# A graph network on one core: edge pairs counted a tile ahead, and attention entered without transfers

## What was changed

In the first part the input x is loaded at the start on ScalarE's queue and not among the bases; the first five pairs are started between the last blocks of the bases; in RGCN0 each tile's products are interleaved with the pairs of the next tile, and VectorE's `low_part` and `self_term` come in another order among `heat` and `sum_basis2`. The table's loads are issued a few scatters later than the last one of their tile, and not a whole tile later. Before CONV0 the load of the adjacency waits for the stores of `conv_in`. The sums of the counts stay in SBUF and are not stored and loaded again. The weights for the scores are made in CONV1. In the last SAGE layer transposing and scoring follow each aggregated tile, ScalarE turns the counts into a mask in place, the scores are spread by matmuls with a broadcast column in place of DRAM, three heads' maxima are taken before the attention, and the rows of two heads are spread by matmuls too.

```diff
-SUMS_FIRST = 6
+SUMS_FIRST = 8
 SUMS_PER_TILE = 3
 SUMS_EARLY = SUMS_FIRST + 5 * SUMS_PER_TILE
 SUMS_PAIRED = SUMS_FIRST + NT * SUMS_PER_TILE
-SUMS_AT = 30
+SUMS_AT = 20
+SUMS_EVERY = 4
+PAIR_AT = 42
...
-                if n == 16:
-                    move(first_x, a["x"].rearrange("(t p) f -> p t f", p=P), first_x_in)
...
             sp.wait_ge(agg_mm, agg_before(CONV0))
+            sp.wait_ge(hin_stored, 16 * NT)
             for n in range(2):
                 half = slice(5 * n, 5 * n + 5)
                 move(adjacency[:, half].rearrange("p t n -> p (t n)"), weight_d[:, 25 * n:25 * n + 25, :].rearrange("p m c -> p (m c)"), adjacency_in)
-            sp.wait_ge(typed_summed, NT)
-            move(sum_d, sums, sum_stored)
...
-            sp.wait_ge(agg_mm, agg_before(GAT))
-            sp.wait_ge(sum_stored, 32)
-            move(mask.rearrange("p k n -> p (k n)"), count_d.rearrange("p m c -> p (m c)"), mask_in)
-            move(total, sum_d, total_ready)
-            sp.wait_ge(score_row, 1)
-            sp.dma_start(rows_d[0], score_rows).then_inc(rows_stored, 16)
-            sp.wait_ge(rows_stored, 16)
-            for h in range(HEADS):
-                sp.dma_start(ad_rows[:, h, :], rows_d[0, h].partition_broadcast(128)).then_inc(adrow_in, 16)
...
-                if t:
-                    load_table(t - 1)
+                    if t and c == columns_before(t) + 2:
+                        load_table(t - 1)
...
-                if l == SAGE2:
-                    pool.wait_ge(split_done, splits_before(GAT))
+                if l == CONV0:
+                    pool.wait_ge(typed_summed, NT)
+                    for hd in range(HEADS):
+                        pool.dma_start(gat_w[:, :, hd * LAT:(hd + 1) * LAT],
+                                       a["L3_gnn_W"][hd].rearrange("(k p) f -> p k f", p=128)).then_inc(a_in, 16)
...
+                if n >= PAIR_AT and (n - PAIR_AT) % 4 == 0:
+                    pair((n - PAIR_AT) // 4)
...
             pe.wait_ge(weights_in, 16 * loads_before(RGCN1))
-            pe.wait_ge(combined_act, 1)
+            pe.wait_ge(combined_act, 4)
+            pe.wait_ge(combined_dve, 2)
             transpose_tile(RGCN0, 0)
-            pe.wait_ge(combined_act, 2)
-            pe.wait_ge(combined_dve, 1)
-            pair(0)
             low, up = (0, 1), (2, 3)
             for t in range(NT):
+                def next_pair(i):
+                    if t + 1 < NT:
+                        pair(5 * t + 5 + i)
                 if t + 1 < NT:
                     transpose_tile(RGCN0, t + 1)
                 pe.wait_ge(hT_ready, t + 1)
                 gate_product(RGCN0, t)
                 z_product(RGCN0, t, 0)
-                pair(5 * t + 1)
+                next_pair(0)
                 z_product(RGCN0, t, 1, low)
-                pair(5 * t + 2)
+                next_pair(1)
                 z_product(RGCN0, t, 1, up)
-                pair(5 * t + 3)
+                next_pair(2)
                 self_product(RGCN0, t, low)
-                pair(5 * t + 4)
+                next_pair(3)
                 self_product(RGCN0, t, up)
-                if t + 1 < NT:
-                    pair(5 * t + 5)
+                next_pair(4)
 
...
+                    if l == SAGE2 and t:
+                        transpose_tile(GAT, t - 1)
+                    if l == SAGE2 and t > 1:
+                        node_scores(t - 2)
+            transpose_tile(GAT, NT - 1)
+            node_scores(NT - 2)
+            node_scores(NT - 1)
+            pe.wait_ge(score_row, 2)
+            for t in range(NT):
+                last = pe.transpose(ps[0:P, 3, 8 * t:8 * t + 8], score_rows[:, t * P:(t + 1) * P], ident[0:8, 0:8])
+            last.then_inc(columns_ready, 1)
+            def spread_scores(h):
+                if h >= 2:
+                    pe.wait_ge(adrow_ready, h - 1)
+                for c in range(3):
+                    nodes = slice(512 * c, min(512 * c + 512, NODES))
+                    last = pe.matmul(ps[:, 5 * (1 - h % 2) + c, 0:nodes.stop - nodes.start], lhsT=ident[0:8, h:h + 1].broadcast_to([8, 128]),
+                                     rhs=score_rows[:, nodes], start=True, stop=True)
+                last.then_inc(adrow_mm, 1)
+            def spread_tops(h):
+                pe.wait_ge(top_ready, h + 1)
+                for v in range(2):
+                    pe.wait_ge(adrow_ready, 3 + v)
+                    if h:
+                        pe.wait_ge(headrow_ready, v + 1)
+                    for t in range(NT):
+                        last = pe.matmul(ps[:, 5 * (1 - v) + t // 4, (t % 4) * P:(t % 4 + 1) * P], lhsT=score2[0:P, h, v, t:t + 1].broadcast_to([P, 128]),
+                                         rhs=ident[0:P, 0:P], start=True, stop=True)
+                    last.then_inc(headrow_mm, 1)
+            pe.wait_ge(agg_out, agg_before(GAT))
+            pe.wait_ge(hT_ready, NT * (GAT + 1))
+            spread_scores(0)
+            spread_scores(1)
+            pe.wait_ge(score_copied, 1)
             pe.wait_ge(weights_in, 16 * loads_before(GAT + 1))
-            transpose_tile(GAT, 0)
-            for t in range(NT):
-                if t + 1 < NT:
-                    transpose_tile(GAT, t + 1)
-                pe.wait_ge(hT_ready, NT * GAT + t + 1)
-                node_scores(t)
             for t in range(NT):
                 z_product(GAT, t)
+                if t == 1:
+                    spread_scores(2)
+                if t == 3:
+                    spread_scores(3)
+                if t == 6:
+                    spread_tops(0)
+            spread_tops(1)
...
-                pe.wait_ge(top_row, max(2, h + 1))
+                if h >= 2:
+                    pe.wait_ge(top_row, h - 1)
...
+            x_rows = a["x"].rearrange("(t p) f -> p t f", p=P)
+            act.dma_start(first_x[0:MOST_ROWS], x_rows[0:MOST_ROWS]).then_inc(first_x_in, 16)
+            act.dma_start(first_x[MOST_ROWS:P], x_rows[MOST_ROWS:P]).then_inc(first_x_in, 16)
...
+                if d >= 25 and d % 2 == 1:
+                    empty_pair((d - 25) // 2)
...
             for t in range(NT):
-                empty_pair(5 * t)
+                if t:
+                    empty_pair(5 * t + 4)
                 if t + 1 < NT:
                     copy_hT(RGCN0, t + 1)
                 open_gates(RGCN0, t)
                 if t == 6:
                     act.wait_ge(basis2_used, SUMS_EARLY)
                 high_part(RGCN0, t, 0)
-                empty_pair(5 * t + 1)
-                empty_pair(5 * t + 2)
+                if t + 1 < NT:
+                    empty_pair(5 * t + 5)
+                    empty_pair(5 * t + 6)
                 high_part(RGCN0, t, 1)
-                empty_pair(5 * t + 3)
-                empty_pair(5 * t + 4)
+                if t + 1 < NT:
+                    empty_pair(5 * t + 7)
+                    empty_pair(5 * t + 8)
...
+            for t in range(NT):
+                std(2 * NT + t)
+                if t:
+                    copy_hT(GAT, t - 1)
+                act.wait_ge(agg_mm, agg_before(SAGE2) + t + 1)
+                act.activation(counts[0:P, t, :], counts[0:P, t, :].bitcast(F32), ACT.Relu, bias=far[0:P, :], scale=-FAR).then_inc(masked, 1)
+            copy_scores(0)
+            copy_hT(GAT, NT - 1)
+            copy_scores(1)
...
+            copy_ad_row(0)
+            copy_ad_row(1)
             for t in range(NT):
                 high_part(GAT, t)
+                if t == 1:
+                    copy_ad_row(2)
+                if t == 3:
+                    copy_ad_row(3)
+                if t == 6:
+                    copy_head_rows(0)
+            for n in range(2):
+                act.wait_ge(x_stored[n], 16 * 15)
+            copy_head_rows(1)
 
...
-            for n in range(SUMS_FIRST):
+            for n in range(SUMS_FIRST - 4):
...
-            for t in range(NT):
-                split_edges(t)
-                for i in range(NT // 2):
-                    heat(NT // 2 * t + i)
-                    if t == 0 and i == 1:
-                        dve.wait_ge(basis_used, NBAS)
-                        dve.tensor_copy(wts[64:128, 1], ps[64:128, 4:8, :]).then_inc(combined_dve, 1)
-                    if i % 2 == 0:
-                        sum_basis2(SUMS_FIRST + SUMS_PER_TILE * t + i // 2)
-                    if i == 1:
-                        low_part(RGCN0, t, 0)
-                    if i == 3:
-                        low_part(RGCN0, t, 1)
-                    if i == 4:
-                        self_term(RGCN0, t)
+            split_edges(0)
+            heat(0)
+            heat(1)
+            for m in range(2, 6):
+                sum_basis2(SUMS_FIRST - 6 + m)
+                if m == 5:
+                    split_edges(1)
+                heat(m)
+            dve.wait_ge(basis_used, NBAS)
+            for q in range(2):
```

(190 more changed lines are left out.)

80 lines of the change are left out of this document (23 added, 57 removed).

## The computation

```python
w = einsum('rb,bio->rio', att, basis)             # L0: 30 bases, 2 relations, two layers
msg_r = sigmoid(x_j @ gate_w[r]) * x_j @ w[r]     # by edge type
out = segment_sum(msg, row) + x @ root + bias
...
h = relu(diag * (x @ W0) + segment_sum(edge_vals * (x @ W1)[src], dst) + b)   # L1: two layers
...
neigh = segment_sum(h[src], dst) * inv_deg        # L2: three layers
h = h @ Ws_self + neigh @ Ws_neigh + b
...
h = einsum('hif,ni->hnf', W, x)                   # L3: attention, 4 heads of 128
logits = leaky_relu(a_src . h[src] + a_dst . h[dst], 0.2)
attn = softmax(logits over the edges of one src)
out = x + segment_sum(attn * h[dst], src)
```

## The kernel as it stood

| what | value |
|---|---|
| time, median of 3 (lowest, highest) | 1780.98 us (1778.6, 1781.35) |
| the profiled execution: its time, its span | 1778.11 us, 1776.4 us |
| TensorE busy (matmul) | 1511.0 us, 85% |
| VectorE busy | 794.8 us, 45% |
| ScalarE busy | 392.1 us, 22% |
| GpSimd busy | 298.8 us, 17% |
| bytes moved by DMA | 148.98 MB, mean 84 GB/s |

### One profiled run, no edit

One profiled execution on the slowest core, in us unless ns is written; L12 is line 12 of the kernel. 1 busy time (PEld: TensorE's weight loads), 2 busy tenths in 40 slices (PEclk: granted clock), 3 DMA queues, 4 the chain that ended last, 5 costly groups with the idle time before them and its releaser, 6 DMA issues.

```text
span 1776.4 us, 14398 instructions
## 1 busy us (share of the span) xinstructions
PE 1511.0 (85%) x5660; PEld 894.3 (50%) x5660; DVE 794.8 (45%) x1139; ACT 392.1 (22%) x589; POOL 298.8 (17%) x303
## 2 busy tenths in 40 slices
PE   6688777786997999979999999999999985955566
PEld 2234444443774447734444444456465464625565
DVE  8163777875673113322111154122122163069997
ACT  1122232322222112211001100100101100119875
POOL 2788788200000001100000011000000021000000
PEclk9899898998998999989999999999999996678999
DMA  8996333333231003370300234510010037220111
GB/s 213 231 319 208 96 91 69 99 93 110 94 132 36 0 1 118 87 164 1 124 0 1 67 97 99 105 55 0 0 54 1 1 106 177 78 78 30 44 44 30
DMA packets 58135, 148.98 MB, mean 84 GB/s; under 512 B 18009, under 2 KB 29611, under 8 KB 57046
## 3 DMA queue, kind: packets, MB, share of 16 engines
q1 hardware_dynamic: 26571, 91.75, 17.5%
q0 software_dynamic: 18480, 46.71, 10.5%
q10 hardware_dynamic: 13000, 9.38, 2.0%
HBM read 118.37 MB, written 26.11 MB: 81 GB/s over the span
## 4 chain that ended last, share of the span: by engine, by line
PE 67%; DVE 15%; DMA 9%; ACT 4%; issue 4%; POOL 0%; SPq 0%; DVEq 0%; ACTq 0%; POOLq 0%
PE ps L755 30%; PE ps L838 11%; PE ps L831 10%; PE ps L844 5%; DMA arena<-in_L_gnn_basis 4%; PE ps L728 3%; DVE arena L1545 2%; PE ps L749 2%; DVE arena L1601 2%; DVE arena L1255 2%; DMA arena<-x_resid 2%; DMA conv_in<-arena 1%; ACT arena L1157 1%; ACT arena L1158 1%; DVE arena L1323 1%
## 5 line engine op out<-in xcount | busy, mean ns | idle before, releaser
L755 PE MATMUL ps<-arena 128*125 128x512 f32 x1360 | 621.0, 608 | 16.5 <-DVE arena L1343 10.2
L755 PEld LDWEIGHTS ps<-arena 128*125 128x125 f32 x1360 | 252.7, 192 | 305.4 <-issue 286.9
L635 POOL DMA_INDIRECT edge_table<-arena x160 | 217.0, 1356 | 84.1 <-issue 83.8
L838 PE MATMUL ps<-z_rel,wide 125*125 125x512 f32 x800 | 190.4, 401 | 13.5 <-DMA gate_w<-in_L_gnn_gate_w 11.4
L838 PEld LDWEIGHTS ps<-z_rel,wide 125*125 125x125 f32 x800 | 151.2, 189 | 53.5 <-DMA gate_w<-in_L_gnn_gate_w 12.2
L831 PE MATMUL ps<-arena 125*125 125x512 f32 x400 | 172.0, 592 | 0.0
L983 PE MATMUL ps<-arena 125*125 125x129 f32 x800 | 106.4, 294 | 63.7 <-DVE arena L1601 59.1
L844 PE MATMUL ps<-z_sage,counts 125*125 125x512 f32 x600 | 141.7, 396 | 12.3 <-DVE arena L1446 7.5
L728 PE MATMUL ps<-arena 128*128 128x512 f32 x240 | 117.4, 642 | 35.4 <-DMA arena<-in_L_gnn_basis 25.3
L1255 DVE SCALAR_TENSOR_TENSOR arena<-arena,att 128x1024 f32<-128x1024 f32 x116 | 142.7, 1278 | 7.3 <-DMA arena<-in_L_gnn_basis 7.1
L1036 ACT ACTIVATE arena<-ps 128x500 f32<-128x500 f32 x80 | 46.4, 588 | 413.1 <-PE ps L749 413.1
(11 more groups left out here) (181 smaller groups left out, 1356.0 us busy)
## 6 DMA issues: line engine op xcount, KB each, us to landing
arena<-in_L_gnn_basis SPq DMA_DIRECT2D x120, 512.0 KB, 5.1
x_resid<-arena POOLq DMA_DIRECT2D x30, 250.0 KB, 2.7
arena<-gat_rows SPq DMA_DIRECT2D x12, 625.0 KB, 5.3
adj_weight<-arena ACTq DMA_DIRECT2D x50, 122.1 KB
counts<-adj_count POOLq DMA_DIRECT2D x1, 6103.5 KB, 35.2
arena<-adj_weight SPq DMA_DIRECT2D x2, 2929.7 KB
arena<-x_resid POOLq DMA_DIRECT2D x20, 250.0 KB, 3.2
arena<-in_L_gnn_W POOLq DMA_DIRECT2D x4, 1024.0 KB, 7.7
```

Source lines behind the costliest of these rows:

```text
L635: pool.indirect_dma_start(table_d, bass.IndirectOffsetOnAxis(slot[:, c:c + 1], 0), rec[:, c, :], None, bounds_check=last_slot, oob_is_err= ...
L755: last = pe.matmul(bank, lhsT=hT_tile(g)[:, k, :], rhs=w(k), start=(k == 0), stop=(k == KT - 1))
L838: last = pe.matmul(bank, lhsT=wide[0:P, g % 2, k, r, :], rhs=z_rel[0:P, k, r, s, :], start=(k == 0 and r == 0 and s == 0), stop=(k == NT - ...
```

## Measured

Change in run time: -6.9%.

The kernel after takes 1659.52 us (1655.82 to 1664.76) against 1781.16 of the kernel before in the same comparison: a ratio of 0.9311 (0.927 to 0.9353), or 122 us less, where 129 were forecast. The profiled execution of after took 1655.82 us, with a span of 1654.1.

A forecast was written before the change was run, and what follows sets the result against it. The prediction took waits between engines and for transfers as the loss, with RGCN0's tiles then bound a little above the busier engine. Savings of 42 + 22 + 58 + 8 = 130 us led to 1652 us, between 1625 and 1685.

The forecast's parts named there:

- RGCN0's tiles go from 27.7 us to 23.5 or 24: In RGCN0, one-hots made a tile earlier bring each tile a little above the busier engine; nine tiles give some 32 us.
- Moving five pairs among the bases and loading the input earlier: Ahead of RGCN0's tiles, pairs moved to where transfers set the pace and earlier input give, as a guess, 10 us.
- The scatters end near 320 us: In RGCN0, GpSimd's scatters at 1.77 us each end near 320 us, so the last tiles' tables arrive just in time.
- Holding the adjacency's load back: Between RGCN1 and CONV0, the 26.09 us store of the layer's input should take about 4, giving 22 us.
- The first exponential comes 58 us sooner: At the attention's entry, loads go and scoring moves behind aggregation, against 15 us more for maxima: some 58 us sooner.
- Ten maxima fewer inside the attention: Inside the attention, where ScalarE nearly keeps pace with VectorE, ten maxima fewer give perhaps 8 us.
- the sum of 130 us: Over the whole kernel, the forecast savings added up: 42 + 22 + 58 + 8 = 130 us.

## Review

### Why the prediction was right, and which of its steps missed

The main cause of the 122 us is that waits between engines and for transfers went, in the first layer, before CONV0 and at the entry of the attention, while the engines kept nearly all their work. With the pairs a tile ahead (and what goes with it: the early input, VectorE's order, the earlier table loads) alone, the kernel took 1732.08 us in place of 1775.29. With all the rest alone it took 1707.22 in place of 1776.18, of which one line, the adjacency's load held back until the layer's input is stored, makes 12 us (1763.64 in place of 1775.29). In the traces the work up to the first aggregation shrank by 44.5 us, the way from there to CONV0's aggregation by 13.9, the entry of the attention by 51.4 (54.1 less 2.7 given back among the last aggregations) and the attention itself by 12.5. Not all of it is waiting: TensorE was busy for 18.6 us less with 32 matmuls more, at a mean granted clock of 0.966 in place of 0.936. Before, it transposed and scored the last layer's tiles at 0.50 after 18 idle us; after, what is left of that work lies mostly among the aggregations, at 0.97 to 1.00.

- *RGCN0's tiles go from 27.7 us to 23.5 or 24, as neither engine has to answer within the tile.* The mechanism is right, the price forecast a little high. Six tiles took 22.4 us each; VectorE and TensorE, busy for 77 and 78% of the tiles before, were busy for 92%. TensorE's waits for one-hots in the stage of the tiles fell from 57.3 to 23.4 us. The order of VectorE's loop is not the cause: with the old order put back, and the pairs still a tile ahead, five tiles took 21.4 us each and the kernel 1648.72 us beside 1775.29 of before, a ratio of 0.9291 where the whole change has 0.9311: no slower.
- *Moving five pairs among the bases and loading the input earlier give another 10 us.* The sum holds, the place does not. The first tile's gate opened at 165.8 us, before at 166.2: nothing was won at the start, though five pairs more lie in it. The last tile has no pairs left, and from its gate to the aggregation it took 23.4 us in place of 31.2. The early input kept the start where it was: with the input loaded among the bases again, and its square roots taken later, the first gate opened at 183.9 us and the kernel took 1666.86 us, a ratio of 0.94 where the whole change has 0.9311. Which of the two moves counts was not separated.
- *The scatters end near 320 us and the last tables come just in time.* This step missed. The price of 1.77 us a scatter held, but 160 of them from 47.6 us end near 330; 320 is where the kernel before ended. And with the early input the first bases come late, VectorE's work on the edges waits for TensorE, and the scatters began at 57 us and not at 47 (at 46.2 with the input loaded late); the last one began at 338.5. VectorE waited 12.1 us for tables, and the eighth tile took 27.7 us in place of 22.4. From 57 us until the scatters end they make up the chain that ended last, 14% of it in all where GpSimd had 0% before: by the chain it is they, and no longer the two engines of the tiles, that set the time of this layer. Whether an earlier start of the scatters alone would shorten it stays open.
- *Holding the adjacency's load back gives 22 us.* The mechanism is right, the term was mis-sized: 12 us alone. The chain's wait of 26.09 us for the store was read as lost time, but TensorE did the products of the next layer's first two and a half tiles meanwhile and stood idle for only 10.2 us. What it costs is the distance from one aggregation to the next, 88.3 us before (762.99 to 851.31) and 75.6 after (717.23 to 792.83).
- *The first exponential comes 58 us sooner, with thirty maxima at 1.5 us on VectorE as what stands before it.* Nearly: 51.4, and 48 with all the rest alone, where the granted clock of this stretch was 0.86 and not 0.91. The step that failed is the engine. The thirty maxima took 46 us, but TensorE's product (36.7 us of busy time) and its spreading of scores and maxima (11.1 and 9.3 us) filled the same stretch, and VectorE waited 9.3 us for the rows behind them. Before, 25 of the product's 36 us ran beside the transfers of the scores, and so it had no place in the sum; without these transfers it lies on the path. With half of the product left out, the time from the first maximum to the first exponential fell from 60.0 to 50.9 us, and VectorE's maxima were the chain.
- *Ten maxima fewer inside the attention give 8 us.* 12.5. VectorE's busy time from just before the first exponential to the end fell from 162.04 to 147.38 us, the ten maxima at 1.46 us each, and VectorE was the busier engine there (ScalarE 138.49 before).

The misses are of 2.5 to 10 us and cancel in part: 2.5 more in RGCN0, 8 to 10 less at the store, 7 less at the entry, 4.5 more in the attention. That the sum of 130 us came so close to the measured 122 is to that extent luck.

### What to carry to other kernels

Where two engines are each busy for three quarters of a loop and wait for each other in turn, make one engine's input a whole round ahead; then the price of a round is close to the busier engine's work, and the next limit is whoever feeds the round, here GpSimd's scatters. A long wait on the chain is worth only what the engines behind it had not done already, so measure from a fixed event to a fixed event. When transfers are replaced by matmuls, add them to that engine's own work in the same stretch before naming the engine that bounds it.

### What the runs showed of the hardware

A small store suffered from a large load on another queue. The 250 KB stores of the layer's input took 3.4 us as a median, and the last one 26.09 us beside the load of the adjacency (2929.7 KB twice). With that load held back until the stores had landed, the longest of the ten took 9.8 us. The Trainium skill ("Trainium Kernel Development and Optimization", Key Constraints) says that the transfers of the SP, ACT and POOL queues run on the same 16 engines and interleave; by that rule, the trace agrees that another queue is no shelter.

GpSimd's scatters took longer while the others were busier: from 188 to 322 us one took 1428 ns in the mean before and 1546 ns after, while VectorE's busy share rose from 77 to 92%; with VectorE's old order put back it was 1498 ns, at 92% too. The Trainium skill ("GPSIMD Engine Reference", Specifications) says that GpSimd shares its SBUF interfaces with VectorE and that they contend when VectorE reads two SBUF inputs. The one-hots do so, but no run here separates this from the other traffic.
